# Delta rule with precomputed transition matrices: one TensorE-VectorE round trip per chunk instead of two

### What does this kernel compute?

```python
H = 16; MB = 16; LR = 1.0                  # 16 heads of 16 columns, chunks of 16 tokens
k = x @ Wk.T ; v = x @ Wv.T                # by head; k is then rotated (rope)
W0 = eye(16)                               # per head
inv_n = 2.0 / (MB * Dh)
def step(W, kv):
    kc, vc = kv                            # 16 tokens x 16
    z = kc @ W
    grad = kc.T @ ((z - vc) * inv_n)
    return (W - LR * grad, z)
_, zs = lax.scan(step, W0, (k_c, v_c))     # 64 chunks, one after the other
out = layernorm(zs) * ln_gamma + ln_beta
return out @ Wo.T
```

### Which lines change?

The recurrence is carried by matrices that are made ahead: A = I - (K^T K)/128 and Bt = (K^T V)/128 per chunk and pair of heads, masked to the two heads. ScalarE now scales keys and values into one tensor `KV` (four groups of 32 columns: keys of the first chunk of a block, keys of its second chunk, values of both). One product of 128 columns per pair of heads and block gives all four matrices. Half of the batches (k = 0 to 7, the first group of tokens) are made at the end of the features stage, where VectorE masks and GpSimd adds the identity. The other half (k = 8 to 15) are made in the chain: in each of the first 32 chunks TensorE makes a quarter of a batch behind its read-out, ScalarE takes batches out of PSUM, and GpSimd masks them and adds the identity. A chunk of the chain is now one product per half and pair (`advance`) and one addition on VectorE. All states are kept in `W`, and the read-out writes the transposed output into PSUM, where nobody in the chain waits for it; ScalarE copies a quarter at a time. The spare products in the chain are gone; three stand before the last turn. The order of outputs, the layer norm and the projection behind are as before.

```diff
+            def transitions(k):
+                if k == 0:
+                    pe.wait_ge(xc_done, DC * NG)
+                    pe.wait_ge(kv_done, 4 * NU)
+                if k >= 2:
+                    pe.wait_ge(m_out, 2 * (k - 1))
+                for x in range(4):
+                    b, c = 2 * k + x // 2, x % 2
+                    for j in range(P // B):
+                        rows = slice(B * j, B * j + B)
+                        mm = nc.tensor.matmul(xp[k % 2][rows, x * P:(x + 1) * P], Kt[rows, c, b, :],
+                                              KV[rows, c, b, :, :].rearrange("p a n -> p (a n)"),
+                                              start=True, stop=True, skip_group_check=True)
+                mm.then_inc(m_full, 1)
...
                 if delta is not None:
+                    if i == NW - 1:
+                        for k in range(4):
+                            transitions(k)
                     delta_value(i)
+                    if i == NW - 1:
+                        for k in range(4, 8):
+                            transitions(k)
...
-            def scale_k(i):
-                act.wait_ge(k_turned, i + 1)
-                for x in range(2):
-                    nc.scalar.activation(K[x][:, i % NU, pairs(i), :], Kt[:, i % NU, pairs(i), :], ACT.Copy,
-                                         scale=half[:, x:x + 1]).then_inc(k_done, 1)
+            def scale_kv(i):
+                for src, turned, first in ((Kt, k_turned, 0), (V, v_done, 2)):
+                    act.wait_ge(turned, i + 1)
+                    for x in range(2):
+                        nc.scalar.activation(KV[:, i % NU, pairs(i), first + x, :], src[:, i % NU, pairs(i), :],
+                                             ACT.Copy, scale=half[:, x:x + 1]).then_inc(kv_done, 1)
...
+            if delta is not None:
+                for k in range(8):
+                    pool.wait_ge(m_out, 2 * (k + 1))
+                    part = AB[:, 2 * k:2 * k + 2, :, :, :].rearrange("p b c x n -> p (b c) (x n)")[:, :, 0:2 * B]
+                    nc.gpsimd.tensor_tensor(part, part, masks[:, 2:4, :].rearrange("p a n -> p (a n)").unsqueeze(1)
+                                            .broadcast_to([P, 4, 2 * B]), ALU.add)
...
+            def take_transitions(k):
+                dve.wait_ge(m_full, k + 1)
+                full = xp[k % 2][:, :].rearrange("p (b n) -> p b n", b=4)
+                mask = masks[:, 0:2, :].rearrange("p a n -> p (a n)").unsqueeze(1).broadcast_to([P, 4, 2 * B])
+                out = AB[:, 2 * k:2 * k + 2, :, :, :].rearrange("p b c x n -> p (b c) (x n)")
+                nc.vector.scalar_tensor_tensor(out[:, :, 0:2 * B], full[:, :, 0:2 * B], -1.0, mask,
+                                               ALU.mult, ALU.mult).then_inc(m_out, 1)
+                nc.vector.tensor_tensor(out[:, :, 2 * B:4 * B], full[:, :, 2 * B:4 * B], mask,
+                                        ALU.mult).then_inc(m_out, 1)
...
+                    if i >= NW - 1:
+                        for k in range(4 * (i - NW + 1), 4 * (i - NW + 2)):
+                            take_transitions(k)
...
             @block.tensor
             def _(pe):
+                def advance(c, t):
+                    pe.wait_ge(w_done[c], t + 1)
+                    for j in range(PAIRS):
+                        mm = nc.tensor.matmul(Wb[c][pair(j), 0:B], AB[pair(j), t // 2, c, t % 2, :],
+                                              W[pair(j), c, t, :], start=True, stop=True, skip_group_check=True)
+                    mm.then_inc(u_done[c], 1)
                 def read_out(c, t):
-                    pe.wait_ge(w_done[c], t + 1)
-                    if t >= 2:
-                        pe.wait_ge(e_done[c], t - 1)
+                    q, at = divmod(t, QS)
+                    cols = slice(c * QC + at * C, c * QC + at * C + C)
                     for j in range(PAIRS):
-                        mm = nc.tensor.matmul(Zp[c][t % 2][pair(j), 0:B], kT[pair(j), c, t // 2 * B:(t // 2 + 1) * B],
-                                              W[c][pair(j), :], start=True, stop=True, skip_group_check=True)
-                    mm.then_inc(z_done[c], 1)
-                def update(c, t):
-                    pe.wait_ge(e_done[c], t + 1)
+                        mm = nc.tensor.matmul(Zb[q % 2][pair(j), cols], W[pair(j), c, t, :],
+                                              kT[pair(j), c, t * C:(t + 1) * C], start=True, stop=True,
+                                              skip_group_check=True)
+                    if c == DC - 1 and at == QS - 1:
+                        mm.then_inc(z_full, 1)
+                def transitions(k, x):
+                    if x == 0 and k >= DONE + 2:
+                        pe.wait_ge(m_read, 2 * (k - DONE - 1))
+                    b, c = 2 * k + x // 2, x % 2
                     for j in range(PAIRS):
-                        mm = nc.tensor.matmul(Wp[c][pair(j), 0:B], K[t % 2][pair(j), c, t // 2, :],
-                                              E[t % 2][pair(j), c, t // 2, :],
-                                              start=False, stop=True, skip_group_check=True)
-                    mm.then_inc(u_done[c], 1)
+                        mm = nc.tensor.matmul(Mb[k % 2][pair(j), x * P:(x + 1) * P], Kt[pair(j), c, b, :],
+                                              KV[pair(j), c, b, :, :].rearrange("p a n -> p (a n)"),
+                                              start=True, stop=True, skip_group_check=True)
+                    if x == 3:
+                        mm.then_inc(m_full, 1)
                 def turn(q):
-                    pe.wait_ge(turned, q + 1)
-                    if q >= 2:
-                        pe.wait_ge(t_out, q - 1)
+                    pe.wait_ge(z_out, q + 1)
+                    if q >= 1:
+                        pe.wait_ge(t_out, q)
                     for i in range(2):
                         for c in range(DC):
                             at = (i * DC + c) * P
-                            mm = nc.tensor.transpose(T[q % 2][:, at:at + P],
-                                                     ZT[:, c, (2 * q + i) * P:(2 * q + i + 1) * P],
+                            mm = nc.tensor.transpose(T[:, at:at + P], ZT[q % 2][:, c, i * P:(i + 1) * P],
                                                      consts["ident"][:, :])
                     mm.then_inc(t_full, 1)
-                for c in range(DC):
-                    for j in range(PAIRS):
-                        mm = nc.tensor.matmul(Wp[c][pair(j), 0:B], consts["ident"][pair(j), pair(j)],
-                                              consts["ident"][pair(j), pair(j)],
-                                              start=True, stop=True, skip_group_check=True)
-                    mm.then_inc(u_done[c], 1)
-                pe.wait_ge(v_done, DC * SEQ // N)
+                pe.wait_ge(kv_done, 4 * DC * (SEQ // N))
                 for t in range(NS):
                     q, at = divmod(t, QS)
+                    if t % 4 == 0 and t // 4 >= DONE:
+                        pe.wait_ge(ab_done, t // 4 - DONE + 1)
+                    for c in range(DC):
+                        if t < NS - 1:
+                            advance(c, t)
+                        else:
+                            pe.wait_ge(w_done[c], t + 1)
                     if q >= 2 and at == 0:
-                        pe.wait_ge(t_out, q - 1)
+                        pe.wait_ge(z_out, q - 1)
                     for c in range(DC):
                         read_out(c, t)
-                    spare(nc, T[q % 2], consts, 1)
-                    if t == 0:
-                        pe.wait_ge(k_done, 2 * DC * (SEQ // N))
-                    if t < NS - 1:
-                        for c in range(DC):
-                            update(c, t)
-                        spare(nc, T[q % 2], consts, 1)
-                    if q >= 1 and at == QS - 2:
+                    if t < 4 * (ALL - DONE):
+                        transitions(DONE + t // 4, t % 4)
+                    if q >= 1 and at == TURN_AT:
                         turn(q - 1)
+                spare(nc, S, consts, 3)
                 turn(NQ - 1)
             @block.scalar
             def _(act):
-                for q in range(NQ):
+                def copy_z(q):
+                    act.wait_ge(z_full, q + 1)
+                    if q >= 2:
+                        act.wait_ge(t_full, q - 1)
+                    nc.scalar.activation(ZT[q % 2][:, :, :].rearrange("p c n -> p (c n)"), Zb[q % 2][:, :],
+                                         ACT.Copy).then_inc(z_out, 1)
+                def copy_t(q):
                     act.wait_ge(t_full, q + 1)
-                    nc.scalar.activation(Zt[:, 2 * q:2 * q + 2, :].rearrange("p t d -> p (t d)"), T[q % 2][:, :],
+                    nc.scalar.activation(Zt[:, 2 * q:2 * q + 2, :].rearrange("p t d -> p (t d)"), T[:, :],
```

(120 more changed lines are left out.)

### What did one profiled run look like?

How to read it: one execution, slowest core, us unless ns; L and a number is a source line. 1 busy time by engine, 2 the same in 40 slices (tenths; PEclk the granted TensorE clock), 3 DMA queues, 4 the chain that set the end, 5 groups by cost and what they waited for, 6 DMA issues and landing times. The chain is left out here.

```text
span 1576.7 us, 31013 instructions; the slowest of 8 cores (1553.4 to 1576.7 us)
## 1 busy us (share of the span) xinstructions
PE 1482.6 (94%) x12086; PEld 1066.3 (68%) x12098; DVE 1042.1 (66%) x1994; ACT 894.2 (57%) x1846; POOL 386.3 (24%) x573
## 2 busy tenths in 40 slices
PE   5999999999998989988987999999999997999998
PEld 4999999999997754445732233333334896999997
DVE  4778778778665643356478899999972425566663
ACT  3777777777776511004322799999995312444442
POOL 3224224224223421212470111111110001333320
PEclk9999999999999996699996799999999887899999
DMA  3001000000000010000051000000000003222200
GB/s 106 34 14 35 34 14 35 32 17 28 1 1 1 1 48 2 3 9 1 29 178 67 16 27 27 27 27 27 2 1 8 1 1 105 83 82 81 81 28 8
DMA packets 17859, 52.04 MB, mean 33 GB/s; under 512 B 2857, under 2 KB 5417, under 8 KB 15154
## 3 DMA queue, kind: packets, MB, share of 16 engines
q1 hardware_dynamic: 17714, 50.05, 9.5%
HBM read 47.81 MB, written 2.23 MB: 32 GB/s over the span
## 5 line engine op out<-in xcount | busy, mean ns | idle before, releaser
L2066 DVE TENSOR_REDUCE ga5m_nm<-ga5m_M 128x1 f32<-128x1024 f32 x256 | 299.3, 1219 | 20.0 <-PE ga5m_M L1918 19.1
L2028 ACT ACTIVATE ga5m_pr<-ga5m_E 128x512 f32<-128x512 f32 x512 | 266.3, 606 | 12.3 <-PE ga5m_E L1960 10.2
L1918 PE MATMUL ga5m_M<-ga_K,ga_Q 48*128 48x512 bf16 x512 | 166.3, 406 | 8.1 <-DVE ga5m_nm L2066 7.1
L1960 PE MATMUL ga5m_E<-ga_Q,ga_K 51*128 51x512 bf16 x512 | 166.5, 389 | 1.1 <-ACT ga_Q L2022 0.2
L1987 PE MATMUL ga5m_O<-ga5m_pr,ga_Vx 128*32 128x256 f32 x2048 | 150.9, 390 | 0.0
L288 POOL TENSOR_TENSOR all_X<-all_X,at_part 128x512 f32<-128x512 f32 x64 | 82.5, 1290 | 260.3 <-ACT at_part L475 260.3
L602 DVE CUSTOM_DVE_ANT_0 at_S<-at_S,at_cap 128x128 f32<-128x128 f32 (+7 forms) x128 | 97.3, 760 | 19.2 <-PE at_S L333 19.2
L1960 PEld LDWEIGHTS ga5m_E<-ga_Q,ga_K 51*128 51x128 bf16 x512 | 41.1, 93 | 101.6 <-ACT ga5m_pr L2028 76.0
L483 ACT ACTIVATE at_prob<-at_S,at_nmin 128x128 f32<-128x128 f32 (+7 forms) x128 | 94.8, 740 | 1.7 <-DVE at_nmin L602 1.7
L1987 PEld LDWEIGHTS ga5m_O<-ga5m_pr,ga_Vx 128*32 128x32 f32 x2048 | 47.1, 109 | 70.9 <-issue 44.0
L1224 DVE TENSOR_TENSOR ff_hf<-ff_sil,ff_up 128x512 f32<-128x512 f32 (+1 forms) x56 | 36.3, 648 | 82.9 <-ACT ff_sil L1125 82.9
(11 more groups left out here) (481 smaller groups left out, 4399.9 us busy)
## 6 DMA issues: line engine op xcount, KB each, us to landing
at_raw<-in_pack SPq DMA_DIRECT2D x8, 1027.0 KB, 6.5
at_slope<-in_slopes SPq DMA_DIRECT2D x16, 512.0 KB, 4.2
at_raw_qk<-in_qk SPq DMA_DIRECT2D x16, 256.0 KB, 4.5
at_raw_vo<-in_vo SPq DMA_DIRECT2D x16, 256.0 KB, 4.4
ga_Q<-ga_qs SPq DMA_DIRECT2D x16, 192.0 KB
at_traw<-in_gu SPq DMA_DIRECT2D x8, 256.0 KB, 2.7
s_wug<-in_ug SPq DMA_DIRECT2D x1, 2048.0 KB, 15.7
ga_Q<-ga_qs SPq DMA_DIRECT2D x16, 128.0 KB
```

Source lines behind the costliest of these rows:

```text
L1918: mm = nc.tensor.matmul(Mb[i % 2][:, x * 512:(x + 1) * 512], Q[n % SLOTS][0:FULL, qh, slot, q0:q0 + P], K[n % SLOTS][0:FULL, x * 512:(x + ...
L1960: nc.tensor.matmul(Eb[:, i % 3, :], K[n % SLOTS][rows, kt * P:(kt + 1) * P], Q[n % SLOTS][rows, qh, slot, :], start=True, stop=True).then_ ...
L2028: nc.scalar.activation(pr[:, e % NR, :], Eb[:, i % 3, :], ACT.Exp, scale=scale).then_inc(emptied, 1)
L2066: nc.vector.tensor_reduce(nm[h % 2][:, r:r + 1], Mb[i % 2][:, :], AX.X, ALU.max, negate=True).then_inc(m_read, 1)
```

### What were the times without the change?

| | |
|---|---|
| time, median of 3 runs | 1571.89 us (1567.74 to 1578.29) |
| profiled execution, its own time | 1578.46 us |
| span of its slowest core | 1576.7 us (cores 1553.4 to 1576.7) |
| TensorE busy | 1482.6 us (94%) |
| VectorE busy | 1042.1 us (66%) |
| ScalarE busy | 894.2 us (57%) |
| GpSimd busy | 386.3 us (24%) |
| features of the delta rule | about 566 to 600 us of the span |
| chain of 64 chunks | about 600 to 699 us |
| projection behind it | about 703 to 720 us |

### What was expected?

The prediction took the chain of 64 chunks, alternating between TensorE and VectorE, to bound the kernel. Chain 62 us plus 8 us of added features work, against 98, is 28 us less: 1544 us, range 1525 to 1558.

### Did it help?

Faster: a run takes 1.4% less time than it did.

The changed kernel takes 1549.54 us, the median of its four runs, against 1571.89 us before (1574.96 us with a fourth run of the kernel before, of 1578.03 us). The ratio is 0.9856 (95% interval 0.9825 to 0.9887): 1.4% faster, about 22 us. The profile is of core 4, the slowest, with a span of 1548.1 us.

A forecast was written before the change was run, and what follows sets the result against it.

The forecast's parts named there:

- the chain: The 64 chunks, about 98 us before: 32 at 1.2 us and 32 at 0.75 us, together 62 us at half clock.
- the price of a chunk: In the chain at half clock: 0.37 us per 16 records, four 128-column products below 0.45 us; 1.2, then 0.75 us.
- Half clock without the spares: With no spare products, half clock was expected throughout the chain, perhaps also in some of the projection behind: 1544 us.
- better case: Clock restored inside the chain: about 45 us at full clock, 44 us less in all; no chance given.
- The work added in front: End of the features stage: eight batches of masking, an exposed third copy and a closing GpSimd addition, about 8 us more.
- The last quarter and the projection: Turning the last quarter saves about 1 us, three earlier turns cost as much; half clock perhaps reaches the projection.
- The way to slower: In the chain, four 128-column products don't overlap, 1.7 us a chunk; low clock lasts through the projection: about 1590 us; slower 0.04.

### Why the prediction's time was right and its chain was not

The forecast was 1544 us, 28 us less; measured were 1549.54 us, 22 us less. The direction and the place of the gain were right. The largest term, the chain, was forecast at 62 us and measured 68.7, and this nearness is luck: two errors went against each other.

- **Main cause.** One of two round trips per chunk, with its spare product, was removed, and the 64-chunk chain went from 98.3 to 68.7 us; that is the gain, less 8.5 us of work added in front. How much of it is the trip and how much its spare is not separated, as no run took the spares out of the kernel before: there, at half clock, VectorE had the state ready at 642.22 us and the next products began 0.20 us later, behind the spare. What bounds the chain now is mainly neither the round trip nor TensorE's work, but the delivery of TensorE's instructions: the chain has about as many instruction records as before (4600 against 4372), they come in blocks of 256, and TensorE stood still at nearly every block's end, 16 times for 19.6 us on the slowest core. With the read-out products on bfloat16 values, in one pass instead of two (1000 fewer records, no wait moved), the chain took 52.1 us; with the read-out issued twice (2000 more that nobody waits for) 95.0 us; with spare products added, which are work and hardly any records, 68.8 us. In all four kernels that is 3.66 to 3.82 us for 256 records. With all products of the chain in one pass, which halves the records and makes the output too coarse to use, the pauses fell to 0.8 us, the chain to 36.3 us and the time to 1515.99 us, at half clock nearly throughout.
- **The blocks.** The Trainium skill, on the page "Runtime: NRT & Kernel Launch", section "Instruction fetch mechanics", says that an engine's instructions are streamed in blocks of 16 KiB, 256 instructions, the next one while the current one is executed, and that crossing a block is "mostly hidden". The trace agrees on the block (17 packets of 16 KB in the chain, 256 records between two pauses); the crossing left no pause in the chain before the change, at 5.8 us a block, and is not hidden after it: 0.6 to 1.7 us each, and here the measurement decides.
- **The step that failed: the price of a chunk.** The forecast took 0.37 us for the issue of the 16 product records of a trip at half clock, once for the advance (the product that carries the state on) and once for the read-out, and 0.45 us for the four 128-column products: 1.2 us a chunk in the first half of the chain, 0.75 in the second. Measured between pauses were 0.85 and 0.64 us at half clock, and 0.57 us at full clock in the first half. The 128-column products were priced well (0.41 us until the next advance). The 0.37 us was read from the first product to the spare product behind the group, and was not the issue alone: where small products follow small products, the loads of the read-out begin 0.2 us after the first product of the advance, at half clock too (650.91 to 651.09). Why the spare, which takes the whole array, came later was not tested.
- **The step that was missing: pauses.** Such chunks make 36 to 47 us in all, and three turns of the output about 3 us more. The forecast had no term for the 19.6 us of pauses, so that 62 us was near 68.7 for a wrong reason. The rate could have been asked for: 80 records in a chunk of 0.57 us are 140 per us, while the kernel before never took more than about 58 per us over 10 us (289 product records and 286 weight loads), and 256 in 3.7 us are 69.
- **Half clock without the spares.** The forecast expected a granted clock of 0.50 throughout the chain. It came in part (0.54 to 0.62 in the mean of the chain, 1.00 from 607 to 616 us and again from 630 to 636 us on the slowest core), and it is not what the chain mainly waited for. The forecast's better case, the clock restored and 44 us less, did not come where the clock was high: with a spare product per chunk it was 0.83 to 0.95, the chain 68.8 us and the time 1551.21 us. That case's sum was also loose: 62 us scaled by the forecast's own 199 to 289 are 43 and not 45, and 45 and 8 against 98 are 45 less and not 44.
- **The work added in front.** 8 us were forecast, 8.5 us measured: the chain begins at 606.7 instead of 598.2 us (mean of eight cores). VectorE's masking ends at 605.7 us on the slowest core, in operations of about 0.4 us.
- **The last quarter and the projection.** About 1 us less and perhaps some more at low clock were expected; from the chain's end to the FFN it is 22.0 us before and 22.1 after on the slowest cores, and 0.6 us less in the mean of the eight.
- **The way to slower.** The forecast's way to slower was that the four 128-column products would not overlap and cost 1.7 us a chunk. Each on its own quarter of rows and columns, they do run side by side: 0.41 us at half clock until the next advance.

What stays open is why a block's packet starts only 1.1 to 1.8 us after TensorE has begun the block before, why this is longer in the second half of the chain, and whether it can be moved. No kernel here tried it.

### What carries over to other kernels?

When a chain of small products is made tighter, count TensorE's records per microsecond (weight loads and products; a float32 product of this chain leaves two of each, a bfloat16 one one of each) and compare with the rate at which they were delivered: here 256 records took 3.7 to 3.8 us in the mean of the four chains that it held back, and 3.5 us at the least from one pause to the next in the changed kernel. Idle time before a product that waits for nothing, with the mark "issue", at a constant count of records, is the sign of it. Then fewer instruction records help: one-pass types did here, while fewer and larger products were not tried. A higher granted clock did not shorten the chain as a whole, and leaving its spare products out did not either.

### What did the runs show of the hardware that was not expected?

- TensorE went through a chain of small products at 67 to 70 records per us in four kernels with 3576 to 6648 records, at mean clocks of the chain from 0.50 to 0.95; between pauses it did 140 per us at full clock.
- A block's packet took 0.9 to 1.4 us of DMA time, but the cycle from block to block took 3.5 to 4.4 us on the changed kernel's slowest core.
- With one spare product of 512 columns per chunk the mean granted clock of the changed kernel's chain was 0.83 to 0.95; the kernel before, with two per chunk, had 0.71 in its chain, whose first 58 us were at 0.50.
